# x with WA loaded from ScalarE's queue, and five more dummies on TensorE, in an eight-core two-block kernel

## The chip, the cores and the metric

The kernel runs on all 8 cores of one Trainium2 chip, four on each of its two dies. Each core works on one sequence of its own with its own copy of the weights, and no core waits for another. The time is the device time of the slowest core in microseconds (us). All data are float32.

## What is computed

The input is x of shape (8, 256, 256), one sequence of 256 tokens by 256 channels for each core. Four sublayers follow each other, each with a residual and a layer norm behind it. The first is the one that the change touches:

```python
r = sigmoid(einsum('bsd,hd->bsh', x, Wa) + ba)
i = sigmoid(einsum('bsd,hd->bsh', x, Wx) + bx)
log_a = -C * softplus(-Lam) * r
a = exp(log_a)
u = sqrt(1.0 - a ** 2) * (i * x)
h = a_t * h + u_t              # a scan over the tokens, y holds all h
x = layernorm(x + y)
```

The second is a routed mixture of eight experts (hidden sizes 128 to 512, computed densely) with a shared expert and a core branch, the third an attention with decaying running sums, the fourth a gated feed-forward with a Walsh-Hadamard transform before its last product.

```python
x = layernorm(x + experts(x))
x = layernorm(x + running_attention(x))
x = layernorm(x + einsum(fwht(silu(x @ W1.T) * (x @ W3.T)), W2))
```

## The kernel before

The 256 tokens are two halves of 128 (`HALVES`). Each engine has its own block in which the order of the work is written out by hand, and engines meet only at semaphores. All weights lie in one wide tile `weights_sb` of 128 rows. Its first columns come from the tensor `start`: x of the first half (X0), then WA, the weights of the r gate, then WX, those of the i gate, then x of the second half with the constants (from X1_COLS). The rest comes from `weights`.

SyncE issues all loads, one behind the other on one queue (L250 to L265): the small table of vectors, x with WA (384 KB, signal `x0_wa_loaded`), WX (256 KB, `wx_loaded`), x1 with the constants (400 KB, `x1_cst_loaded`), bias rows, and then eleven loads of weights (L248). Among them are two of the experts' second weights; the second of the two, `ew2b_loaded`, is the seventh of the eleven.

TensorE begins with dummy matmuls on a tile of zeros (`keep_warm`, L290, matmul in L293): one 512 columns wide and five 128 wide (L537, L538), started by a memset of VectorE. Their output goes to a bank that nothing reads at that time. Then come the gate products, `gate_products(h, g)` for half h and gate g (r is g = 0, i is g = 1), four matmuls each (L286). A float32 matmul stands as two records in the trace. Ahead of the r products of the first half it waits for x with WA; ahead of its i products it runs two dummies and waits for WX; ahead of the r products of the second half it waits for x1 with the constants. One 512-wide dummy follows, then the Hadamard products (L307) among which the transpose of y (`turn_y`, L346) stands and waits for the scan's result. Later, `idle(0, 20)` (L334) makes twenty narrow matmuls (40 records); the last twelve of them (24 records) wait for `ew2b_loaded` (L331).

ScalarE's first instruction is a one-element Exp (`load_table`, L688), which waits for a memset of GpSimd and has an automatic table load ahead of it. Then three small activations on the vectors (L770 to L773), and the tanh of r and i (`gate`, L704) behind the products, the exp and tanh of the decay (`tanhs`), and the root with its own table load (L708). VectorE turns the vectors into the constants `four_softplus` (last instruction in L1129), which the decay steps (L873) need with the tanh of r, and does the scan and its sum with x (L897).

Of the kernel before, what the change touches and what calls it, by code (L numbers as in the profile page):

```python
# [14 lines left out]
P = 128  # L15
# [38 lines left out]
def _cols(n):  # L54
    global _at
    _at += n
    return _at - n
# [3 lines left out]
X0 = _cols(CT * P)  # L61
WA = _cols(CT * D)
WX = _cols(CT * D)
# [36 lines left out]
def program(nc, start, weights, vectors, bias_rows, out):  # L100
# [5 lines left out]
    with ExitStack() as ctx:  # L106
        def sb(name, shape):
            return ctx.enter_context(nc.sbuf_tensor(name, shape, f32))
# [4 lines left out]
        w = sb("weights_sb", [P, WCOLS])  # L113
# [74 lines left out]
        def S2(name):  # L188
# [4 lines left out]
        vec_loaded, x0_wa_loaded, wx_loaded, x1_cst_loaded, bias_loaded = (  # L193
            S(n, 16) for n in ("vec_loaded", "x0_wa_loaded", "wx_loaded", "x1_cst_loaded", "bias_loaded"))
# [30 lines left out]
        def at(h):  # L225
            return slice(h * P, (h + 1) * P)

        def gate_out(h, g, c):

            n = g * CT + c  # L230
            return (upto if g else turn[1])[:, c * P:(c + 1) * P] if h else bank[n][:, 0:P]
# [10 lines left out]
        @block.sync  # L242
        def _(sp):
            def load_start(lo, hi, signal):
                sp.dma_start(w[:, lo:hi], start[:, lo:hi]).then_inc(signal.sem, 16)

            def load(lo, hi, signal):
                sp.dma_start(w[:, lo:hi], weights[:, lo - START_COLS:hi - START_COLS]).then_inc(signal.sem, 16)  # L248

            sp.dma_start(vec[:], vectors).then_inc(vec_loaded.sem, 16)  # L250
            load_start(X0, WX, x0_wa_loaded)
            load_start(WX, X1_COLS, wx_loaded)
            load_start(X1_COLS, START_COLS, x1_cst_loaded)
            sp.dma_start(bias_part[:], bias_rows).then_inc(bias_loaded.sem, 16)
            load(W2, W2 + FT * D // 2, w2a_loaded)
            load(W2 + FT * D // 2, W2_END, w2b_loaded)
            load(DOWN, W2, dense_loaded)
            load(EW2_END, EW1_MID, ew1a_loaded)
            load(W2_END, EW2_MID, ew2a_loaded)
            load(EW1_MID, EW1_END, ew1b_loaded)  # L260
            load(EW2_MID, EW2_END, ew2b_loaded)
            load(EW1_END, UP_END, core_loaded)
            load(UP_END, ATTN_END, attn_loaded)
            load(W1, W3, w1_loaded)
            load(W3, WCOLS, w3_loaded)  # L265
            sp.wait_ge(out_ready[0].sem, out_ready[0].nth())
            sp.dma_start(out[at(0), :], out_tok[0][:]).then_inc(out_stored.sem, 16)
            sp.wait_ge(cols_ready.sem, cols_ready.nth(0))
            sp.dma_start(out[at(1), 0:P], out_tok[1][:, 0:P]).then_inc(out_stored.sem, 16)
            sp.wait_ge(out_stored.sem, out_stored.nth(2))  # L270
# [3 lines left out]
        def _(pe):  # L274
            def gate_products(h, g):
                if g == 0:
                    loaded = x1_cst_loaded if h else x0_wa_loaded
                    pe.wait_ge(loaded.sem, 16)
                base, signal = ((WA, r_z), (WX, i_z))[g]
                if h == 0 and g == 1:  # L280
                    keep_warm(2, P)
                    pe.wait_ge(wx_loaded.sem, 16)
                for c in range(CT):
                    for kt in range(CT):
                        col = base + (c * CT + kt) * P
                        last = pe.matmul(gate_out(h, g, c), w[:, col:col + P], x[h][:, kt, :],  # L286
                                         start=kt == 0, stop=kt == CT - 1)
                    last.then_inc(signal[h].sem, 1)

            def keep_warm(n, width=512):  # L290

                for _ in range(n):
                    pe.matmul(outs[1][:, 0:width], warm[:].broadcast_to([P, P]), warm[:].broadcast_to([P, width]), start=True, stop=True)  # L293
# [241 lines left out]

            pe.wait_ge(warm_ready.sem, warm_ready.nth())
            keep_warm(1)  # L537
            keep_warm(5, P)  # L538
            gate_products(0, 0)
            gate_products(0, 1)  # L540
            gate_products(1, 0)
            gate_products(1, 1)
            keep_warm(1)
# [137 lines left out]
        def _(act):  # L681
# [4 lines left out]
            def load_table(function, of=neg_half):  # L686

                act.activation(ser[:, 4, 0:1], of[:, :], function).then_inc(table_loaded.sem, 1)  # L688
# [75 lines left out]
                act.activation(ff_t[h][:, j, :], in_ring(h, j)[:, 0:P], ACT.Tanh, scale=0.5).then_inc(ff_tanh[h].sem, 1)  # L764


            act.wait_ge(setup_pool.sem, setup_pool.nth(0))
            load_table(ACT.Exp)
            act.wait_ge(vec_loaded.sem, 16)
# [575 lines left out]
```

## Time and profile before

| | us |
|---|---|
| median of 3 runs | 89.82 |
| lowest run | 89.39 |
| profiled execution, its own time | 89.69 |
| span of the profiled execution, slowest core (core 4) | 87.7 |
| span, fastest core (core 7) | 85.4 |
| TensorE busy on the page's core, of its span of 87.6 | 79.1 (90%) |
| VectorE, ScalarE, GpSimd busy there | 58.5, 39.5, 9.1 |

The span is the time from a core's first to its last instruction; the time of an execution holds what lies around it as well. Times of instructions are microseconds from the span's start. PE is TensorE's matmul side, PEld its weight loads, DVE is VectorE, ACT ScalarE, SPq and ACTq the queues' issuing instructions of SyncE and ScalarE, and L293 is line 293 of the kernel. Ends of matmuls are modelled, so the ends of two neighbours can overlap.

### The profile page before, as it was taken

The numbers are of one execution on the slowest core, as the hardware profiler recorded it, in microseconds if no ns is written. First come the engines' busy times: TensorE is split into PE (matmuls) and PEld (weight loads), VectorE is DVE, ScalarE is ACT, GpSimd is POOL, SyncE is SP. The second block draws the span as 40 slices with busy tenths as digits, with TensorE's granted clock in tenths as the row PEclk, the third lists the DMA queues.
The fourth block names the chain that finished last, engine by engine and source line by source line (L and its number), as shares of the span: only waits on it lengthen the run. The fifth ranks groups of instructions, "written<-read, shape, count | busy, mean of one in ns | idle before, by whom it ended". The sixth has DMA issues, their size and how long they took to land.

```text
span 87.6 us, 1637 instructions; the slowest of 8 cores (85.4 to 87.7 us)
## 1 busy us (share of the span) xinstructions
PE 79.1 (90%) x576; PEld 69.0 (79%) x576; DVE 58.5 (67%) x205; ACT 39.5 (45%) x112; POOL 9.1 (10%) x24
## 2 busy tenths in 40 slices
PE   5949996998999999999999799799999999999920
PEld 3739972456789999998997697599998969999910
DVE  0471259998999695866978678275998562629670
ACT  6203499599618763889950110314323031312710
POOL 6000002300300200002000422020003020002000
PEclk9999999999999999999999999999999999999999
DMA  0899999999999920000000000000000000000012
GB/s 7 161 209 256 312 277 302 333 337 322 301 363 299 344 109 0 7 0 0 0 0 0 0 7 0 0 4 0 0 0 0 0 0 7 0 0 0 0 60 60
DMA packets 2617, 8.93 MB, mean 102 GB/s; under 512 B 425, under 2 KB 818, under 8 KB 2226
## 3 DMA queue, kind: packets, MB, share of 16 engines
q1 hardware_dynamic: 2466, 8.77, 32.9%
q8 instruction: 4, 0.07, 0.3%
q10 hardware_dynamic: 144, 0.07, 0.3%
q14 instruction: 3, 0.02, 0.1%
HBM read 8.57 MB, written 0.26 MB: 101 GB/s over the span
## 4 chain that ended last, share of the span: by engine, by line
PE 64%; ACT 12%; DVE 11%; DMA 6%; issue 2%; POOL 1%; SPq 0%; DVEq 0%
PE bank L499 15%; PE bank L421 9%; PE bank L396 8%; DMA weights_sb<-in_start 6%; PE bank L522 4%; PE bank L286 3%; PE bank L462 3%; ACT L708 3%; PE bank L516 2%; PE bank L486 2%; PE bank L307 2%; PE bank L439 2%; ACT L755 1%; ACT L688 1%; PE bank L448 1%
## 5 line engine op out<-in xcount | busy, mean ns | idle before, releaser
L499 PE MATMUL bank<-x_turned,weights_sb 128*128 128x128 f32 x128 | 15.6, 275 | 0.0
L736 ACT ACTIVATE expert_hidden<-bank,vectors_sb 128x128 f32<-128x128 f32 x42 | 13.2, 373 | 5.3 <-PE bank L396 5.1
L499 PEld LDWEIGHTS bank<-x_turned,weights_sb 128*128 128x128 f32 x128 | 15.2, 192 | 0.2
L421 PE MATMUL bank<-weights_sb,expert_hidden 128*128 128x128 f32 x80 | 12.8, 281 | 0.7 <-DVE mixture L975 0.5
L396 PE MATMUL bank<-gelu_h,weights_sb 128*128 128x128 f32 x84 | 13.1, 279 | 0.2 <-ACT gelu_h L727 0.2
L421 PEld LDWEIGHTS bank<-weights_sb,expert_hidden 128*128 128x128 f32 x80 | 10.6, 191 | 1.7 <-issue 1.6
L396 PEld LDWEIGHTS bank<-gelu_h,weights_sb 128*128 128x128 f32 x84 | 11.2, 192 | 0.7 <-ACT gelu_h L727 0.4
L764 ACT ACTIVATE expert_hidden<-bank 128x128 f32<-128x128 f32 x16 | 4.3, 277 | 14.6 <-PE bank L499 14.4
L293 PE MATMUL bank<-warm 128*128 128x128 f32 (+1 forms) x24 | 7.8, 485 | 0.9 <-DVE warm L1112 0.9
L1031 DVE SCALAR_TENSOR_TENSOR expert_hidden<-expert_hidden,bank 128x128 f32<-128x128 f32 x16 | 4.5, 279 | 5.6 <-ACT expert_hidden L764 5.6
L1253 POOL TENSOR_TENSOR ln_rstd<-ln_rstd,neg_half 128x1 f32<-128x1 f32 x7 | 4.0, 567 | 37.0 <-DVE ln_rstd L903 37.0
L293 PEld LDWEIGHTS bank<-warm 128*128 128x128 f32 x24 | 5.1, 284 | 2.9 <-issue 2.0
L286 PE MATMUL bank<-weights_sb 128*128 128x128 f32 x32 | 5.5, 343 | 1.1 <-DMA weights_sb<-in_start 1.1
L286 PEld LDWEIGHTS bank<-weights_sb 128*128 128x128 f32 x32 | 5.2, 255 | 1.4 <-DMA weights_sb<-in_start 1.4
L975 DVE SCALAR_TENSOR_TENSOR mixture<-bank,gates_tok,mixture 128x128 f32<-128x128 f32 x14 | 4.9, 350 | 2.1 <-PE bank L421 1.4
L462 PE MATMUL bank<-x_turned,weights_sb 128*128 128x128 f32 x48 | 6.0, 277 | 0.0
L462 PEld LDWEIGHTS bank<-x_turned,weights_sb 128*128 128x128 f32 x48 | 5.6, 192 | 0.1
L1035 DVE TENSOR_TENSOR expert_hidden<-bank,expert_hidden 128x128 f32<-128x128 f32 x16 | 4.7, 291 | 0.5
L516 PE MATMUL bank<-weights_sb,expert_hidden 128*128 128x256 f32 x16 | 4.4, 386 | 0.1
L522 PE MATMUL bank<-weights_sb,expert_hidden 128*128 128x128 f32 x32 | 4.2, 275 | 0.0
L688 ACT ACT_TABLE_LOAD x3 | 3.8, 1283 | 0.8 <-PEq L1339 0.7
L684 ACT ACTIVATE x_turned<-bank 128x256 f32<-128x256 f32 x4 | 1.5, 382 | 5.8 <-PE bank L352 5.8
(155 smaller groups left out, 118.5 us busy)
## 6 DMA issues: line engine op xcount, KB each, us to landing
weights_sb<-in_weights SPq DMA_DIRECT2D x3, 1024.0 KB, 20.4
weights_sb<-in_weights SPq DMA_DIRECT2D x4, 512.0 KB, 10.5
weights_sb<-in_weights SPq DMA_DIRECT2D x2, 768.0 KB, 13.7
weights_sb<-in_start SPq DMA_DIRECT2D x1, 400.0 KB, 7.6
weights_sb<-in_start SPq DMA_DIRECT2D x1, 384.0 KB, 5.0
weights_sb<-in_weights SPq DMA_DIRECT2D x1, 384.0 KB, 14.9
weights_sb<-in_weights SPq DMA_DIRECT2D x1, 264.0 KB, 10.5
weights_sb<-in_start SPq DMA_DIRECT2D x1, 256.0 KB, 6.2
```

The costliest lines, as they stand in the source:

```text
L286: last = pe.matmul(gate_out(h, g, c), w[:, col:col + P], x[h][:, kt, :], start=kt == 0, stop=kt == CT - 1)
L293: pe.matmul(outs[1][:, 0:width], warm[:].broadcast_to([P, P]), warm[:].broadcast_to([P, width]), start=True, stop=True)
L396: pe.matmul(first_bank[n][:, 0:P], w[:, col:col + P], h_gelu[h][:], start=True, stop=True).then_inc(hid_z[h].sem, 1)
L421: last = pe.matmul(outs[n % 2][:, 0:L], hid[h][:, t, :], w[:, EW2[e] + j * P:EW2[e] + (j + 1) * P], start=j == 0, stop=j == HID[e] // P - 1)
L462: last = pe.matmul(bk[:, c * P:(c + 1) * P], w[:, col:col + P], x2_t[h][:, kt, :], start=kt == 0, stop=kt == CT - 1)
L499: last = pe.matmul(in_ring(h, j)[:, g * P:(g + 1) * P], w[:, col:col + P], x3_t[h][:, kt, :], start=kt == 0, stop=kt == CT - 1)
L516: last = pe.matmul(ff_out[:, 0:D], ff_hid[0][:, j, :], w[:, W2 + j * D:W2 + (j + 1) * D], start=j == 0, stop=j == FT - 1)
L522: return pe.matmul(ff_cols[c][:, 0:P], ff_hid[1][:, j, :], w[:, lo:lo + P], start=j == 0, stop=j == FT - 1)
L688: act.activation(ser[:, 4, 0:1], of[:, :], function).then_inc(table_loaded.sem, 1)
L736: act.activation(hid[h][:, t, :], first_bank[h * NT + t][:, 0:P], ACT.Gelu, bias=b).then_inc(hid_ready[h].sem, 1)
L975: ins = dve.scalar_tensor_tensor(out=mix[h][:], in0=bk, scalar=gate_tok[h][:, ORDER[o]:ORDER[o] + 1], in1=mix[h][:], op0=ALU.mult, op1=ALU ...
L1035: dve.tensor_tensor(ff_hid[h][:, j, :], in_ring(h, j)[:, P:2 * P], ff_t[h][:, j, :], ALU.mult).then_inc(ff_ready[h].sem, 1)
```

## The change

The load of x with WA leaves SyncE's list and becomes the first instruction in ScalarE's block, with the same columns and the same signal. The 128-wide dummies ahead of the first r products become eight instead of five, and two dummies 128 wide are put ahead of TensorE's wait for x1. Nothing of the result's computation changes.

```diff
             sp.dma_start(vec[:], vectors).then_inc(vec_loaded.sem, 16)
-            load_start(X0, WX, x0_wa_loaded)
             load_start(WX, X1_COLS, wx_loaded)
...
             def gate_products(h, g):
                 if g == 0:
+                    if h:
+                        keep_warm(2, P)
                     loaded = x1_cst_loaded if h else x0_wa_loaded
                     pe.wait_ge(loaded.sem, 16)
...
             keep_warm(1)
-            keep_warm(5, P)
+            keep_warm(8, P)
             gate_products(0, 0)
...
+            act.dma_start(w[:, X0:WX], start[:, X0:WX]).then_inc(x0_wa_loaded.sem, 16)
             act.wait_ge(setup_pool.sem, setup_pool.nth(0))
             load_table(ACT.Exp)
```

## Rows read from the trace of the kernel before

**Rows 1.** The view of the cores: span and mean granted clock.

```profile
core 2: 86.5 us, clock 0.989
...
core 4: 87.7 us, clock 1.000
...
core 6: 86.1 us, clock 1.000
```

**Rows 2.** The chain of waits of core 4: start us, us, what.

```profile
1.17 5.18 DMA weights_sb<-in_start
...
6.39 2.08 PE bank L286 x8
8.47 0.85 PE bank L293 x4
...
10.21 0.37 ACT tanh_i L704
...
23.43 1.23 PE bank L334 x40
```

**Rows 3.** TensorE's instructions in order of time, core 4, then core 3.

```profile
0.91 4.21 PE L293 MATMUL bank<-warm 128*128 128x512 f32 x12 [0.91 <-DVE warm L1112]
6.39 2.08 PE L286 MATMUL bank<-weights_sb 128*128 128x128 f32 x8 [1.27 <-DMA weights_sb<-in_start]
...
13.23 1.02 PE L307 MATMUL bank<-weights_sb 128*128 128x512 f32 x2
15.01 0.41 PE L346 MATMUL bank<-weights_sb,x_plus_state 128*128 128x128 f32 x2 [0.76 <-DVE x_plus_state L897]
...
5.77 2.08 PE L286 MATMUL bank<-weights_sb 128*128 128x128 f32 x8 [0.66 <-DMA weights_sb<-in_start]
```

**Rows 4.** Core 2 in order of time: TensorE, and ScalarE's tanh of i.

```profile
4.91 1.72 PE L286 MATMUL bank<-weights_sb 128*128 128x128 f32 x8
...
8.74 2.05 PE L286 MATMUL bank<-weights_sb 128*128 128x128 f32 x16 [0.77 <-DMA weights_sb<-in_start]
...
22.77 0.86 PE L334 MATMUL bank<-weights_sb,gelu_of_b_spread 128*32 128x128 f32 x24 [0.85 <-DMA weights_sb<-in_weights]
...
7.56 0.37 ACT L704 ACTIVATE tanh_i<-bank,half_gate_bias 128x128 f32<-128x128 f32 x1 [0.53 <-PE bank L286]
```

**Rows 5.** Core 6 in order of time: TensorE, and ScalarE's tanh of i.

```profile
0.91 3.84 PE L293 MATMUL bank<-warm 128*128 128x512 f32 x12 [0.91 <-DVE warm L1112]
6.07 1.16 PE L286 MATMUL bank<-weights_sb 128*128 128x128 f32 x8 [1.32 <-DMA weights_sb<-in_start]
7.06 0.61 PE L293 MATMUL bank<-warm 128*128 128x128 f32 x4
...
8.16 0.37 ACT L704 ACTIVATE tanh_i<-bank,half_gate_bias 128x128 f32<-128x128 f32 x1 [0.53 <-PE bank L286]
```

**Rows 6.** The chain of waits of core 2, where it goes back to a load.

```profile
7.22 15.51 DMA weights_sb<-in_weights
```

**Rows 7.** SyncE, ScalarE and VectorE at the head of core 4, in order of time.

```profile
0.73 0.38 SPq L250 DMA_DIRECT2D vectors_sb<-in_vectors  x1
0.73 1.28 ACT L688 ACT_TABLE_LOAD   x1 [0.73 <-PEq L1339]
...
1.17 1.37 SPq L245 DMA_DIRECT2D weights_sb<-in_start  x3
...
2.67 0.20 ACT L770 ACTIVATE softplus_work<-vectors_sb 128x2 f32<-128x2 f32 x1 [0.44 <-DMA vectors_sb<-in_vectors]
...
5.65 0.16 DVE L1129 TENSOR_TENSOR four_softplus<-softplus_work 128x2 f32<-128x2 f32 x1
```

**Rows 8.** DMA issues of core 4: KB each, median us to landing.

```profile
weights_sb<-in_start SPq DMA_DIRECT2D x1, 256.0 KB, 5.6
...
out<-out_tok SPq DMA_DIRECT2D x1, 64.0 KB, 1.6
out<-out_tok ACTq DMA_DIRECT2D x1, 64.0 KB, 1.6
```

## The prediction

> **What bounds the kernel now.** I read the view of the cores first: the time is that of the slowest core, and the eight spans differ by more than two microseconds [rows 1]. Core 4 has 87.7 us; the profiled execution took 89.69, so 2.0 us lie around the span, and 89.69 stands 0.1 under the median of the three runs, 89.82. The reader should ask why core 4 is 1.6 us behind core 6 with the same program.
>
> The chain of waits of core 4 [rows 2] begins with the load of x with WA: issued at 1.17, it is there at 6.35. Then come the r products of the first half (L286, eight records, since each f32 matmul leaves two), two dummies, the first i products, the tanh of i at 10.21, and much later the idle-row matmuls (L334) at 23.43. In the order of time of TensorE on core 4 [rows 3] the six dummies run from 0.91 to 5.12, then the engine is idle for 1.27 us for the load, and the r products take 2.08 us. On core 6 [rows 5] the same eight records take 1.16 us. The granted clock stands at 1.00 for both, but a factor of near two on the same tiles is the step between the two levels, 1.2 and 2.4 GHz: core 4 works through its r and first i products at the lower one. Core 6 rose during its dummies (3.84 us for the dummies where core 4 needs 4.21), and kept the level over an idle 1.32 us. Core 3 is like core 4: full-length dummies, idle for 0.66, then 2.08. Core 2 is the telling one [rows 4]: its dummies have the same row as core 4's (0.91, 4.21 us), but x came while they ran, the r products followed at 4.91 without a gap, and took 1.72, so its rate rose inside them. So the cost of the slow cores is a gap at an unlucky moment: where the dummies have not yet raised the clock, an idle 0.66 to 1.27 us puts the rise off beyond the first i products.
>
> From the r products to the tanh of i it is 3.82 us on core 4 (6.39 to 10.21), 2.09 on core 6 (6.07 to 8.16), 2.65 on core 2 (4.91 to 7.56) [rows 2, 4, 5]. That is where 87.7 against 86.1 comes from.
>
> On the fast cores another bound ends last. Core 2's L334 matmuls stop for 0.85 us for expert weights [rows 4], and its chain goes straight back to a DMA issued at 7.22 and landed at 22.73 [rows 6]. The last 24 records of L334 need that load. After them all cores take the same: 86.5 less 22.77 is 63.7 on core 2; on core 4, whose 40 records run from 23.43 without a stop, the last 24 begin 0.37 later (16 of 40 records in 1.23 less 24 in 0.86), at 23.80, and 87.7 less 23.80 is 63.9. So the span is the start of those 24 plus 63.8, and that start is the later of the computed path, which on core 4 is the tanh of i plus 13.6 (23.80 less 10.21), and of the weight stream.
>
> **The change part by part.** *x with WA on ScalarE.* Now SyncE issues vectors from 0.73 and x with WA from 1.17 [rows 7]; ScalarE stands at 0.73 before a table load. A DMA issue there costs the same as on SyncE: the two 64 KB stores at the end land 1.6 us after either's issue [rows 8]. So x with WA is issued 0.44 earlier, and so are WX, x1 and all behind them, as SyncE has one issue less in front. ScalarE pays an issue of some 0.4 before its table load (1.28): that ends at 2.44 instead of 2.01, the first activation after it at 2.7, and the one that waits for the vectors starts at 2.67 now. This is hidden by the wait for the vectors; without that cover it would be 0.4 on the constants. They are ready at 5.81 [rows 7] and first read behind the tanh of r, which cannot come before some 6.5 on a slow core. On core 4 x with WA then lands at 6.35 less 0.44, 5.9.
>
> Two queues now share the DMA engines. Bounds for x with WA: 0.44 earlier if its rows keep ahead of WX's, and, if they share, landing together with WX, which is issued at 1.6 (the second of three issues in 1.37 us from 1.17 [rows 7]) and lands 5.6 later [rows 8], at 7.2; less 0.44 that is 6.75, or 0.4 late. I take the early end, since WX is issued 0.44 behind it as before, and keep 0.4 late for the range.
> The Trainium skill (DMA: Bandwidth & Descriptors, "Issuing engines are not separate DMA queues") says that DMAs started on several engines run on the same 16 DMA engines and interleave, and that only the sequencer's time is saved. By it the sum would be the rival of shared engines below; no row of before has two loads on two queues at once.
>
> *Three more dummies ahead of r.* At the lower level two dummies (four records) are 0.85 [rows 2], so three are 1.28; at the higher one at most 0.6 (0.61 for four records with the drain [rows 5], scaled by 3/2 gives 0.9 with the drain, and 0.6 at half of 1.28). On core 2 the r products came at 4.91 directly behind the five; with eight they can start at 6.19. On core 4, x being there at 5.9, the gap is gone: r starts at 6.19 instead of 6.39, with a busy engine behind it, as on core 2. From r to the tanh of i I take core 2's 2.65: tanh at 8.84 instead of 10.21, 1.37 earlier; bounds are 2.09 (the clock up before r) and 3.82 (no help). The last 24 L334 records could start at 8.84 + 13.6 = 22.4. For core 2 the added dummies are a loss: r 1.28 later, yet in part at the higher level, so the tanh of i at 6.19 + 2.1 to 2.65, 8.3 to 8.8, and its computed path at 21.9 to 22.4. What hides that is the weight load at 22.7; without it, it is a loss of up to 1.28.
>
> *Two dummies ahead of x1.* They stand before the wait for x1 and run while it lasts: core 2 is idle 0.77 there [rows 4], and two take about 0.45 at the higher level. On core 4 there was no wait, so they push the x1 products, one 512-wide dummy and the first hadamard by 0.45 (0.85 at the lower level). What waits is the transpose of y (L346), idle 0.76 before it for the scan's result [rows 3]; TensorE was free from 14.25. As the scan side gains 1.37 and the product side about as much, that slack of 0.76 takes the 0.45. Cost nothing; at most 0.1 at the lower level.
>
> *The stream of weights.* What is late next is the load of expert weights: 22.73 on core 2. It starts 0.44 earlier, but the stream is limited by bandwidth, so between 0 and 0.44 is gained; I take 0.3: 22.4.
>
> Both paths then give 22.4 on the worst core. Span 22.4 + 63.8 = 86.2, plus 2.0: **88.2 us**, 1.6 under the median (1.8%).
>
> **Rivals.**
> 1. *The clock does not rise sooner.* The dummies cover the gap, but the level rises as late as now. For it: core 4's dummies ran 4.2 us without raising it. Against: core 2, where unbroken work did. Then r starts at 6.19 and not 6.39, all else at the lower level: span 87.5, time 89.5.
> 2. *Shared DMA engines (slower).* x with WA lands 0.4 later as its rows alternate with WX's. Core 4 gets x at 6.75; the dummies end at 6.19, a gap of 0.56 remains, near core 3's 0.66 which stayed at the lower level. r starts 0.4 later than now, and the two dummies ahead of x1 at the lower level cost 0.1 more: span 88.2, time 90.2. It decides once x lands so far behind 6.19 that a gap like core 3's is left on a core whose clock is still low. On a core whose clock is up it costs nothing visible.
> 3. *The issue doesn't come first (slower).* If ScalarE does its table load before it issues, x goes out at 2.01 instead of 1.17, lands at 7.2, and the gap is 1.0: span 88.6, time 90.6. For it: table load and SyncE's first issue both start at 0.73 [rows 7], so the load does not wait for anything. Against: the issue is written ahead of the activation which needs the table.
> 4. *The stream gains its full 0.44 and the worst core of eight draws a good one,* while the clock is up before r everywhere: the 24 start at 22.0, span 85.8, time 87.8.
>
> **How the numbers follow.** Forecast 0.60, rival 1 0.17, rival 2 0.10, rival 3 0.04, rival 4 0.09. Range 87.5 to 89.9: it takes in the forecast, rivals 4 and 1, and leaves out the two slow ones and a tail below. The forecast's own range is 87.8 to 88.8, as the landing of one load differs by a microsecond between cores. More than 2% (1.8 us, under 88.0; about what a measurement of this kernel can tell from no change) needs rival 4 or the lower quarter of the forecast: 0.09 + 0.17, so 0.26. Slower by over 2% is past 91.6, beyond every rival: 0.03. Within 2%: 0.71.
>
> **What would show it.** The issue of x with WA at 0.73 on ScalarE's queue and landings between 4.4 and 5.9; no core whose r products take 2.08; r no earlier than 6.19 where the dummies are slow; on every core a wait of L334 for weights, or an end of the computed path within 0.3 of it; spans within a microsecond of one another; 63.8 from the 24 records to the end. It is wrong if x lands later than now, if a core still shows r and i products at the lower level, if the tanh of i of the worst core is after 9, or if the slowest core's chain leads through something else between 10 and 22 us.

## The result and the profile after

The changed kernel takes 88.25 us in the median of six executions (88.21 to 88.9); the kernel before, run beside it, took 90.09. The ratio is 0.987, with a 95% interval of 0.983 to 0.991: 1.3% faster, clear of noise and less than 2%. Forecast was 88.2. The two medians alone would give 0.980; the ratio is not taken from them, as an execution in which one die as a whole runs longer at a lower clock, or which takes over 1.5% more than the quickest of its kernel, is left out of the ratios and not of the medians.

The view of the cores of the changed kernel, four of the eight:

```profile
core 0: 85.7 us, clock 1.000
...
core 3: 86.3 us, clock 0.980
...
core 5: 86.3 us, clock 0.992
core 6: 85.2 us, clock 1.000
```

The spread of the cores is 1.1 us (85.2 to 86.3), where it was 2.3. To [rows 3, 5] answer these on the changed kernel's TensorE, in order of time, first core 5, then core 0:

```profile
0.91 5.49 PE L294 MATMUL bank<-warm 128*128 128x512 f32 x18 [0.91 <-DVE warm L1114]
6.19 1.13 PE L287 MATMUL bank<-weights_sb 128*128 128x128 f32 x8
...
0.91 4.53 PE L294 MATMUL bank<-warm 128*128 128x512 f32 x18 [0.91 <-DVE warm L1114]
5.28 1.05 PE L287 MATMUL bank<-weights_sb 128*128 128x128 f32 x8
```

On core 5 all dummies ran at the lower level (5.49 us for nine is 4.21 and three times 0.43), r starts at 6.19 straight behind them, and its eight records take 1.13 us where cores 0, 3 and 4 had taken 2.07 to 2.08. No core of the eight is above 1.16. On core 0 the clock rose during the dummies. On both there is no idle time between dummies and products: r no longer waits for x, it waits for the dummies. Core 7 alone still waits for x a little: its dummies end at 5.28, x lands at 5.33 and r starts at 5.39.

The head of core 5, ScalarE and then VectorE in order of time, for [rows 7]:

```profile
0.73 0.41 ACTq L768 DMA_DIRECT2D weights_sb<-in_start  x1
1.17 1.28 ACT L689 ACT_TABLE_LOAD   x1 [1.17 <-PEq L1341]
...
3.72 0.20 ACT L772 ACTIVATE softplus_work<-vectors_sb 128x2 f32<-128x2 f32 x1 [1.05 <-DMA vectors_sb<-in_vectors]
...
8.25 0.37 ACT L705 ACTIVATE tanh_i<-bank,half_gate_bias 128x128 f32<-128x128 f32 x1 [0.53 <-PE bank L287]
...
6.70 0.16 DVE L1131 TENSOR_TENSOR four_softplus<-softplus_work 128x2 f32<-128x2 f32 x1
...
7.48 0.64 DVE L875 TENSOR_SCALAR decay_step<-tanh_r,four_softplus 128x128 f32<-128x128 f32 x2 [0.54 <-ACT tanh_r L705]
```

The issue on ScalarE comes first, as written, and the table load behind it. The reader is to see a thing that was not forecast: the vectors are waited for until 3.72, a microsecond longer than before (2.67), and the constants are ready at 6.86 instead of 5.81. The decay step of core 5 still waits 0.54 for the tanh of r, so there this is hidden with half a microsecond to spare. On cores 0, 1, 2, 6 and 7 that spare time is gone: the decay step starts right behind the constants, though the exp after it is still in time, right behind the tanh of i.

The DMA issues of core 5, with KB and us from issue to landing:

```profile
weights_sb<-in_start ACTq DMA_DIRECT2D x1, 384.0 KB, 4.5
...
weights_sb<-in_start SPq DMA_DIRECT2D x1, 256.0 KB, 5.0
```

Over the eight cores x with WA takes 3.4 to 4.6 from its issue, mean 4.05, where it took 3.7 to 5.2, mean 4.46. From 0.73 instead of 1.17 that is a landing 0.85 earlier on average, not 0.44. The vectors take 2.8 on average instead of 1.9. Over all traces of this case the picture is the same: x takes 4.6 on average as the second load of SyncE (four traces) and 4.1 on ScalarE's queue (nine traces), the vectors 2.1 and 3.1.

What ends last now, in the chain of waits of core 3:

```profile
6.70 15.33 DMA weights_sb<-in_weights
...
22.07 0.86 PE bank L335 x24
...
32.64 0.53 PE bank L369 x4
```

The chain goes back to the experts' second weights, landed at 22.03, as on core 2 before [rows 6]. But from 22.07 to the end it is 64.2, not 63.8. Core 0's chain has 0.45 us for the four logit records of L369, where core 3's has 0.53; between 30 and 40 us core 3's granted clock is 0.91 (0.81 from 33 to 37), core 0's 1.00. From its L369 records to the second half's core branch (L440) core 3 takes 18.84 us, core 0 18.41. So core 3 lost 0.4 to a dip of the granted clock. Core 5 has a third ending: its computed path is late enough that it does not wait at L335 (21.41), and then it stands before L440, the core branch:

```profile
24.02 1.10 PE L440 MATMUL bank<-weights_sb,gelu_x_turned 128*128 128x256 f32 x4 [0.37 <-issue]
```

Core 7 stands there for 0.50. The view names no releaser. Ahead of L440 the kernel waits for `core_loaded`, the load of that branch's weights, and in the runs below the gap goes once that load comes earlier.

### The profile page after: what moved, and what is told of

It is laid out like the page before. It is cut to its first block, busy times and chain, and to the rows that moved or that the text cites. A ratio compares the mean times of both kernels' runs of the same rounds, so it can differ in the third digit from the quotient of the medians.

```text
span 86.3 us, 1657 instructions; the slowest of 8 cores (85.2 to 86.3 us)
## 1 busy us (share of the span) xinstructions
PE 78.8 (91%) x586; PEld 68.9 (80%) x586; DVE 58.5 (68%) x205; ACT 39.7 (46%) x112; POOL 9.1 (11%) x24
## 4 chain that ended last, share of the span: by engine, by line
PE 69%; ACT 12%; DVE 11%; issue 3%; POOL 1%; DVEq 0%
PE bank L500 16%; PE bank L422 10%; PE bank L397 8%; PE bank L294 7%; PE bank L523 4%; PE bank L463 3%; ACT L709 3%; PE bank L517 2%; PE bank L440 2%; PE bank L487 2%; PE bank L308 2%; PE bank L287 2%; PE bank L335 2%; ACT L756 1%; ACT L689 1%
## 5 line engine op out<-in xcount | busy, mean ns | idle before, releaser
L294 PE MATMUL bank<-warm 128*128 128x128 f32 (+1 forms) x34 | 9.2, 430 | 0.9 <-DVE warm L1114 0.9
L294 PEld LDWEIGHTS bank<-warm 128*128 128x128 f32 x34 | 6.5, 264 | 2.9 <-issue 2.0
L287 PE MATMUL bank<-weights_sb 128*128 128x128 f32 x32 | 4.1, 277 | 0.0
L287 PEld LDWEIGHTS bank<-weights_sb 128*128 128x128 f32 x32 | 4.0, 199 | 0.0
```

## The experiments

| kernel | median us | ratio to before | 95% interval |
|---|---|---|---|
| the whole change | 88.25 | 0.987 | 0.983 to 0.991 |
| whole_again | 88.66 | 0.987 | 0.980 to 0.994 |
| move_only | 89.17 | 0.989 | 0.985 to 0.994 |
| move_only_2 | 88.77 | 0.988 | 0.981 to 0.994 |
| dummies_only | 91.53 | none | |
| dummies_only_2 | 89.42 | 0.994 | 0.990 to 0.998 |
| no_x1_dummies | 88.84 | 0.992 | 0.989 to 0.995 |
| twelve | 88.82 | 0.989 | 0.985 to 0.994 |
| ew2_first | 88.38 | 0.984 | 0.979 to 0.990 |
| core_first | 87.86 | 0.983 | 0.979 to 0.987 |
| core_first_six | 87.90 | 0.983 | 0.979 to 0.987 |
| x_first_sp | 89.38 | 0.997 | 0.992 to 1.002 |
| core_first_before | 89.52 | 0.995 | 0.990 to 1.000 |

The twelve runs were made in three groups on three chips, each with its own runs of the kernel before: move_only, dummies_only, ew2_first and twelve (before: 89.63); dummies_only_2, no_x1_dummies, core_first and core_first_six (89.58); the other four (89.87). The edits below are against the changed kernel, those of dummies_only and core_first_before against the kernel before.

**move_only and move_only_2: the load's move alone.**

```diff
-                    if h:
-                        keep_warm(2, P)
...
-            keep_warm(8, P)
+            keep_warm(5, P)
```

> Only the load of x with WA moves to ScalarE; five dummies ahead of r, none ahead of x1. Theory (most of the gain is that no core works its r and i products at the lower clock any more): x lands at 4.2 to 5.4 us, so the five dummies (to 4.9 at the lower level) leave gaps of at most 0.5; one or two cores of eight may still show r products of 2.08 us, and the time lies between, 88.5 to 89.3. Rival 1 (the earlier load alone is the gain): 88.2, as with the whole change. Rival 2 (the load's move is worth its 0.44 us only): 89.5.

> The load's move alone, once more, beside the whole change. Theory (the move gives most, the dummies close what gaps it leaves): in some executions a core still has r products of 2.08 us, so the time lies above that of whole_again by 0.3 to 0.8 and scatters more, from 88.1 to 89.5. Rival (the move is all): equal to whole_again within 0.2.

0.989 and 0.988: nearly the whole gain, and equal to whole_again within the intervals. move_only_2 and whole_again, on one chip, have medians of 88.77 and 88.66: the rival's case (equal within 0.2) and not the 0.3 to 0.8 of the theory. But the ratio flatters the first run, as three executions of 89.44 to 89.52 do not count in it. The traced one of them has two caught cores, as cores with r products at the lower level are called from here on. With only the two executions above 95 left out, the median is 89.13 against 89.63 before, a gain of 0.6%. The first profile shows what the move leaves open. TensorE of core 0:

```profile
6.28 2.08 PE L285 MATMUL bank<-weights_sb 128*128 128x128 f32 x8 [1.17 <-DMA weights_sb<-in_start]
```

Core 2 is the same (2.07); these two are the slowest, both 87.3 us, and the execution took 89.44. The second profile has no such core, a slowest span of 86.5, and its execution took 88.27. Apart from two in each run above 95, the executions of the first run lie between 88.06 and 89.52, those of the second between 88.27 and 88.91. So the scatter that was expected is in the first and not in the second. That a core is caught more often in one run than in the other would explain it, but only one execution of each has a trace.

**dummies_only and dummies_only_2: the dummies alone.** The load stays on SyncE.

```diff
                 if g == 0:
+                    if h:
+                        keep_warm(2, P)
...
-            keep_warm(5, P)
+            keep_warm(8, P)
```

> The load stays second on SyncE; eight dummies ahead of r, two ahead of x1. Theory: the dummies end at about 6.2 where the clock is low, x lands at 4.9 to 6.4, so the gap is gone and no core shows r products of 2.08 us; the weight loads are as late as before (22.7 at worst) and set the slowest core: 88.6 to 88.9. Rival (the dummies bring nothing, the load does): 89.8, and cores with r products of 2.08 remain.

> The same kernel as dummies_only, once more, since that run could not be compared. Theory (the dummies alone close the gap): no core with r products of 2.08 us; x lands at up to 6.4 and starts r on the worst core, the weight loads at up to 22.7 set the end: 88.7 to 89.1 (the one quick execution had 88.77). Rival (the earlier load is the whole gain): 89.6 as before.

The first run's six executions went from 88.77 to 96.21 and give no ratio. The second gives 0.994, a gain of 0.6%, at the low end of the 0.5 to 1.0% that the theory's 88.7 to 89.1 would be. Even that is for its seven quickest executions: the median of all twelve, 89.42, is above the theory's range and just 0.2% under the 89.58 of before. In its profile (88.14 us, its quickest) the theory of the gap holds row for row; core 3, TensorE and then ScalarE:

```profile
0.91 5.49 PE L295 MATMUL bank<-warm 128*128 128x512 f32 x18 [0.91 <-DVE warm L1114]
6.39 1.29 PE L288 MATMUL bank<-weights_sb 128*128 128x128 f32 x8
...
8.61 0.37 ACT L706 ACTIVATE tanh_i<-bank,half_gate_bias 128x128 f32<-128x128 f32 x1 [0.53 <-PE bank L288]
```

x is as late as on core 4 before (r at 6.39 in both), and yet r takes 1.29, not 2.08, and the tanh of i is at 8.61, not 10.21. That pair is the cleanest reading of the gap's cost: r starts at the same time, 1.6 us between the two tanhs of i. Why most of its other executions are at 89 and more isn't settled; they have no trace. The first run's traced execution (91.60) shows one way to lose the gain elsewhere. No core has r products above 1.47, but its slowest, core 1 with 89.7 us, waits long for the experts' weights:

```profile
24.26 1.25 PE L336 MATMUL bank<-weights_sb,gelu_of_b_spread 128*32 128x128 f32 x24 [1.86 <-DMA weights_sb<-in_weights]
```

These 24 records start 1.5 later than on core 2 before, and take 1.25 where they take 0.86 elsewhere; the granted clock is 0.50 from 25 to 28 us. So with the head repaired, late weights can still cost 2 us and more.

**whole_again.**

> The whole change once more, to stand beside its parts on one chip. 88.2 to 88.7, ratio 0.984 to 0.991; no core with r products near 2.08 us.

88.66 and 0.987, the same ratio as the first time. All eight cores of its profile have r products of 1.05 to 1.38 us. The profiled execution took 90.79 all the same: core 4 alone has 89.0, and its L440 starts at 26.76 after an idle 1.76 ahead of the core branch. Nor is the price of the later vectors always hidden: on cores 1, 4 and 7 the vectors took 4.0 to 4.5, and the exp of the decay waits 0.20 to 0.61 for the decay step.

**The count over all profiles.** In the four profiles with five dummies (before, move_only, move_only_2, core_first_before) 7 of 32 cores have r products of 2.07 or 2.08 us. In the nine with eight or more it is 0 of 72, the longest is 1.50. With x on SyncE as before it is 5 of 16 with five dummies and 0 of 16 with eight. Eight dummies don't take every gap away: core 1 of dummies_only is idle for 1.14 behind them. But its dummies took 4.46 where they need 5.49 at the lower level, so the clock had risen before the gap, and r took 1.16.

**no_x1_dummies.**

```diff
-                    if h:
-                        keep_warm(2, P)
```

> The whole change without the two dummies ahead of x1. Theory (they cost and bring nothing): 88.2 to 88.5, no difference to the whole change; on cores that wait for x1 the idle time is there instead, up to 1 us, and the rate of the products behind it stays high. Rival (they keep the clock up there): x1 products or what follows them at half the rate on some core, 88.9 or more.

0.992 beside 0.987 for the whole change, on another chip, with intervals that overlap. 88.84 is above the 88.2 to 88.5 of the theory and next to the 88.9 of the rival. In its profile core 1 is idle 0.31 before the x1 products and core 2 1.08, and they take 2.05 for 16 records as on the changed kernel's core 0; no gate products run at the lower rate. So the rival's mechanism isn't there, and whether the two dummies are worth something isn't settled.

**twelve.**

```diff
-            keep_warm(8, P)
+            keep_warm(12, P)
```

> The whole change with twelve dummies ahead of r instead of eight. Theory: r now starts where the dummies end, not where x lands; four more dummies cost 0.22 each at the higher level and 0.43 at the lower, so r starts 0.9 to 1.2 later on every core, tanh of i at 8.2 to 9.4, the 24 records at up to 22.9, time 88.8 to 89.1. Rival (dummies are free as long as weights are waited for): 88.25.

88.82, as expected, but its ratio of 0.989 can't be told from the whole change's 0.987. The rows show the cost. Core 5 in its profile, the slowest with 87.1 us:

```profile
0.91 6.78 PE L294 MATMUL bank<-warm 128*128 128x512 f32 x26 [0.91 <-DVE warm L1114]
7.53 1.05 PE L287 MATMUL bank<-weights_sb 128*128 128x128 f32 x8
```

r starts at 7.53 though x has landed at 4.4, the tanh of i is at 9.52, and the chain of waits begins with the dummies. On this core the dummies are not free: they only are as long as a load ends later.

**x_first_sp: one queue.**

```diff
+            load_start(X0, WX, x0_wa_loaded)
             sp.dma_start(vec[:], vectors).then_inc(vec_loaded.sem, 16)
...
-            act.dma_start(w[:, X0:WX], start[:, X0:WX]).then_inc(x0_wa_loaded.sem, 16)
```

> The whole change, but x with WA is issued by SyncE as its first instruction and the vectors as its second; no load on ScalarE's queue. Theory (the place in time is what counts, not the second queue): x is issued at 0.73 and lands at 4.2 to 5.4 as with the change, WX and the weights 0.44 later than with it; the vectors, behind x on the same queue, land no earlier than x, at 4.5 or later, so the constants are ready at about 8, later than the tanh of i needs them (7.5 to 8.3) on some cores: 88.5 to 89.0. Rival (two queues share and slow x): x lands earlier than in the whole change, by 0.3 or more, and the time is 88.2.

0.997: no gain can be seen, and 89.38 is above the 88.5 to 89.0 that was expected. x lands earlier than with the change, 3.3 to 3.8 after its issue at 0.73 (mean 3.5 against 4.05), so sharing with the vectors and WX does cost x some 0.5. But the vectors now land 3.2 to 4.4 after an issue at 1.17, and they take the lead. The chain of waits of core 2:

```profile
1.17 3.60 DMA vectors_sb<-in_vectors
...
7.77 0.17 DVE four_softplus L1131
```

and ScalarE of the same core in order of time:

```profile
7.55 0.37 ACT L706 ACTIVATE tanh_i<-bank,half_gate_bias 128x128 f32<-128x128 f32 x1 [0.53 <-PE bank L288]
8.56 0.42 ACT L699 ACTIVATE decay_a<-decay_step 128x256 f32<-128x256 f32 x1 [0.64 <-DVE decay_step L875]
```

The constants are ready at 7.94, and the exp of the decay waits 0.64 for the decay step behind them. On the changed kernel's core 2, with its tanh of i at 7.47, the same exp is at 7.74, 0.8 earlier. The exp waits so on 6 of 8 cores here (0.47 to 1.71 us), and on 7 of 72 in the nine traces with x on ScalarE's queue. This shows what the second queue is for: it lets x go at 0.73 without putting the vectors behind it.

**ew2_first, core_first, core_first_six, core_first_before: the order of the weight loads.** ew2_first issues `load(EW2_MID, EW2_END, ew2b_loaded)` ahead of the `ew1b_loaded` one; the others are

```diff
-            load(EW1_MID, EW1_END, ew1b_loaded)
             load(EW2_MID, EW2_END, ew2b_loaded)
             load(EW1_END, UP_END, core_loaded)
+            load(EW1_MID, EW1_END, ew1b_loaded)
```

core_first_six has `keep_warm(6, P)` as well, and core_first_before makes this edit in the kernel before.

> The whole change, and the second load of the experts' second weights is issued one place earlier, ahead of the second load of their first weights. Theory (after the change the slowest cores end by the later of the weight load and the computed path): the load lands by 20, no core waits at L335, every core's 24 records start at its tanh of i plus 13.6; the slowest core is one whose tanh of i is at 8.2, 24 records at 21.85, span 85.7 to 86.2, time 87.8 to 88.2. Rival (another load takes its place): the first weights, now at 22.0 or later, hold the first products of the third expert (L397, at about 26), which they can't as they are 4 us early; a third: the time stays at 88.25, as the computed path is as late as the load.

> The whole change with two loads moved ahead of the second load of the first expert weights: the second load of the experts' second weights, and the one with the core branch's weights, which held L440 for 1.5 us in ew2_first. Theory (loads of weights and the computed path end within 0.3 us of each other after the change): no wait at L335 and none at L440; slowest core by the computed path, tanh of i at up to 8.6, plus 13.6 and 63.8: span 86.0, time 87.7 to 88.1. Rival (the stream as a whole is the bound): the wait moves on to the third expert's first weights, L397 at about 26 us, and the time stays at 88.3.

> As core_first, with six dummies ahead of r instead of eight. Theory: r starts at about 5.3 on a core whose clock is low, x being there at 4.2 to 5.4; the tanh of i of such a core comes 0.3 to 0.5 earlier: 87.4 to 87.8. Rival (with x at up to 6.2 on some cores a gap of up to 0.9 is left again): a core with r products of 2.08 us in the profile, span over 86.8, time 88.3 to 89.

> The kernel before with only the order of the weight loads of core_first. Theory (before, the slowest cores are the ones with r and i products at the lower clock, whose computed path is later than any weight load): 89.3 to 89.7, within 0.3 of before; the profile has a core with r products of 2.08 us as its slowest. Rival (the weight stream is the bound of the kernel before too): 88.8 or less.

In ew2_first no core waits at L335 any more, but the wait moves on, and not to the place that the rival named; 88.38 is above the expected 87.8 to 88.2. TensorE of core 5, the slowest with 86.9 us:

```profile
24.67 1.10 PE L440 MATMUL bank<-weights_sb,gelu_x_turned 128*128 128x256 f32 x4 [1.41 <-issue]
```

With the core branch's load ahead too, the gap is gone on every core, and the time is 87.86, the lowest median of all. Its cores:

```profile
core 0: 84.6 us, clock 1.000
core 1: 85.3 us, clock 0.991
...
core 5: 85.3 us, clock 1.000
```

The chain of core 5 in core_first shows the next bound, the load of x1 with the constants:

```profile
1.63 7.38 DMA weights_sb<-in_start
...
9.05 2.05 PE bank L287 x16
```

The six dummies make no difference to it (0.983 both), so neither the expected gain nor the rival's loss is seen; core 0 there has r from 5.33 for 1.64 us, a clock that rises within r. And the same order of loads in the kernel before brings 0.5%, with an interval from nothing to 1.0%: its slowest cores are these,

```profile
core 1: 87.6 us, clock 1.000
...
core 4: 87.4 us, clock 1.000
```

with r products of 2.08 and 2.07 us and a computed path (L334 at 23.30 on core 1) behind every weight. The other six are between 85.3 and 86.1. Two of these six are an exception that the theory of the gap does not explain. Core 1, then core 7, the same kernel in the same execution:

```profile
6.48 2.08 PE L286 MATMUL bank<-weights_sb 128*128 128x128 f32 x8 [1.36 <-DMA weights_sb<-in_start]
...
6.48 1.16 PE L286 MATMUL bank<-weights_sb 128*128 128x128 f32 x8 [1.36 <-DMA weights_sb<-in_start]
```

Both have the full-length row of dummies (0.91, 4.21) and the same gap, yet core 7 works at the higher level; core 3 is like it, with a gap of 0.94. So such a gap can catch a core and need not. What decides it isn't shown.

The two bounds are shown from both sides: moving weights brings little while cores are caught at the lower level. Beside the whole change it is worth perhaps another 0.4% (0.983 against 0.987), on different chips and with intervals that overlap; beside no_x1_dummies on its own chip it is 87.86 against 88.84, with intervals apart, but those two kernels differ by the two x1 dummies as well. By these numbers core_first is the version to keep.

## Why the prediction was right, point by point

- *The gap at an unlucky moment makes the slow cores.* Held: 7 of 32 cores with five dummies, 0 of 72 with eight or more, and all seven had a gap, of 0.66 to 1.36. It said more than the rows bear where it let every idle 0.66 to 1.27 behind slow dummies put the rise off: two cores of core_first_before had gaps of 0.94 and 1.36 and were not caught.
- *The added dummies close it, r at 6.19 on slow cores.* Held to the hundredth on cores 3 and 5 (6.18, 6.19). The tanh of i was to be at 8.84, taken from core 2; it is at 8.25 on core 5 and 8.16 on core 3, since r took 1.13 and 1.06 and not core 2's 1.72. Mis-sized by 0.6: from r to the tanh of i it is 2.06, at or just under the lower bound of 2.09.
- *x lands 0.44 earlier.* Too small: 0.85 on average. x no longer stands behind the vectors on its queue, which fits x_first_sp, where it stands ahead of them and takes 3.5. Landings from 4.1 to 5.3 were in part earlier than the 4.4 to 5.9 that were to show it.
- *ScalarE's delay is hidden by the wait for the vectors.* Right in effect, wrong in what it left out: the vectors themselves land 0.9 later. Their price was not in the sum at all; it is hidden with 0.54 us on core 5, not on three cores of whole_again, and x_first_sp shows what comes if it isn't.
- *Two dummies ahead of x1 cost nothing.* Not shown either way.
- *Weights 0.3 earlier, 22.4 at worst.* 22.03 at worst, 0.7 earlier.
- *63.8 from the last 24 records to the end.* The step that failed: it holds on cores 0 and 1 (21.87 to 85.7, 22.05 to 85.8), but is 64.2 on core 3 (a dip of the granted clock) and 64.4 on core 5 (its 24 records begin at some 21.9), where the core branch's weights are late. With every core earlier, a load that had been covered came into view.
- *Spans within a microsecond.* 1.1.
- The misses of the weights and of the 63.8 have opposite signs: 22.03 + 64.2 is the same 86.2 or 86.3 as 22.4 + 63.8. The forecast of 88.2 met 88.25 partly by that.
- What the prediction did not separate is which part earns it. It priced the gap's closing through the dummies; the move alone brings 0.988 to 0.989, the dummies alone 0.994, and both 0.987. By the traces they are two ways to the same gain, an earlier x and a longer cover, and these ratios do not add up. How much each is worth stays open: by medians the move's first run is at 0.6% and the dummies at 0.2%.
- Rival 2 was half right: x is slowed by the shared engines (4.05 against 3.5 from its issue), but stays ahead of where it was. The Trainium skill (DMA: Bandwidth & Descriptors, "Issuing engines are not separate DMA queues") has DMAs of several engines interleave on the same 16 DMA engines: the vectors' 0.9 us and x's 0.5 agree with that. It also says that only the sequencer's time is saved: the issue of x moved by 0.44, its landing by 0.85. With one queue and x first the landing is earlier still, 4.2, so the rest of the gain is x's place ahead of the vectors and not a second queue's bandwidth.

## What to carry to other kernels

Where the slowest of many cores sets the time, compare the same rows on a slow and a fast core before thinking of means: here 2.08 against 1.16 us on the same eight records named the cause. Cover the time up to the first real product without a gap, or so long that the clock has risen before the gap, but count the cover's end as a start time of its own. And when the head gets earlier, look at once for the load that was just on time before, since an order of loads is tuned to the lateness that it was made with.

## What was not expected of the hardware

- An idle time of 0.66 to 1.36 us behind dummies at the lower level left TensorE at that level through r and the first i products on seven cores, and did not on two (0.94 and 1.36 us). Core 6 before kept the higher level over 1.32 us [rows 5].
- Later in the kernel the higher level was lost after waits for weights of 1.86 us (dummies_only, core 1) and 1.48 us (x_first_sp, core 3): the granted clock is 0.50 from 25 to 28 us on the first and 0.54 from 26 to 28 on the second, and these were the slowest cores of their executions, 89.7 and 89.5 us. Waits of 1.64 (dummies_only, core 5) and 1.76 us (whole_again, core 4) left it at 1.00.
- A 15 KB load issued in the same instant as a 384 KB load on another queue landed 2.5 to 3.2 us after its issue in the changed kernel's trace, instead of 1.7 to 2.6. Behind it on one queue it took 3.2 to 4.4. Over all nine traces with the two queues the span is 2.4 to 4.8, mean 3.1, so the advantage is one of the mean (3.1 against 3.9).
- Cores 2 and 3 of the changed kernel's trace show the same dip of the granted clock at the same time, to 0.81 from 33 to 37 us, worth 0.3 and 0.4 us. No core of the other 13 traces has one there.
